# Two diffusion steps of a graph network: probabilities split into 16-bit halves and turned by DMA, the weight applied ahead of the product, another split of the threshold search

**Trace summary.** The page is one execution under the profiler, slowest core; times in us unless marked ns, Lnnn a source line. Parts: engine busy times, 40 slices in busy tenths (PEclk is TensorE's granted clock), DMA queues, the critical chain, the costliest instruction groups (busy, mean ns, idle before and its releaser), DMA issues. The chain is left out here.

```text
span 2940.3 us, 32223 instructions
## 1 busy us (share of the span) xinstructions
PE 2221.7 (76%) x8779; PEld 983.1 (33%) x8779; DVE 1825.3 (62%) x3161; ACT 1300.1 (44%) x1485; POOL 1040.4 (35%) x1869
## 2 busy tenths in 40 slices
PE   4969999886588888887847777756776731999599
PEld 2522222234144444443313333323333310444244
DVE  3159999724687777776398677798767736512211
ACT  2447777513355556664145545534554323510300
POOL 0011111121356555565156665646556322000300
PEclk9979999898589999888868888877988975999799
DMA  5220010021100000000210000000000032420000
GB/s 207 101 69 0 29 29 1 0 96 36 35 21 23 17 24 20 23 20 20 102 70 8 16 8 8 16 8 8 8 9 15 15 125 110 176 75 0 4 25 29
DMA packets 50979, 117.98 MB, mean 40 GB/s; under 512 B 4808, under 2 KB 9800, under 8 KB 46728
## 3 DMA queue, kind: packets, MB, share of 16 engines
q1 hardware_dynamic: 47984, 114.92, 10.8%
q10 hardware_dynamic: 2848, 1.58, 0.2%
HBM read 86.00 MB, written 30.47 MB: 40 GB/s over the span
## 5 line engine op out<-in xcount | busy, mean ns | idle before, releaser
L1030 DVE SCALAR_TENSOR_TENSOR scratch<-arena 128x2048 int8<-128x2048 f32 x185 | 493.5, 2667 | 177.8 <-POOLq L997 177.7
L1207 ACT ACTIVATE scratch<-arena 128x2048 int8<-128x2048 f32 x135 | 269.9, 1999 | 420.0 <-POOLq L991 233.9
L528 DVE SCALAR_TENSOR_TENSOR arena<-arena,scratch 128x1024 f32<-128x1024 f32 x256 | 312.7, 1284 | 38.1 <-ACT arena L505 38.1
L505 ACT ACTIVATE arena<-arena,scratch 128x1024 f32<-128x1024 f32 x256 | 273.1, 1138 | 94.2 <-PE banks L577 84.2
L1297 PE MATMUL banks<-eye,arena 128*128 128x128 f32 x512 | 113.9, 381 | 241.8 <-POOL arena L972 238.0
L1210 ACT ACTIVATE scratch<-arena 128x2048 int8<-128x2048 f32 x135 | 269.7, 1998 | 2.6
L571 PE MATMUL banks<-arena,scratch 128*64 128x512 f32 x1024 | 240.3, 608 | 33.1 <-DVE arena L528 26.4
L1309 PE MATMUL banks<-arena 128*128 128x512 f32 x512 | 235.6, 608 | 0.6 <-ACT arena L1236 0.4
L1317 PE MATMUL banks<-arena 128*128 128x512 f16 x1024 | 229.0, 382 | 0.0
L1274 PE MATMUL banks<-arena 64*128 64x512 f32 x256 | 146.1, 720 | 78.4 <-ACT arena L1215 51.2
L972 POOL TENSOR_TENSOR arena<-arena 128x2048 f32<-128x2048 f32 x32 | 180.0, 5626 | 46.2 <-DVE arena L1101 41.7
(11 more groups left out here) (257 smaller groups left out, 3782.6 us busy)
## 6 DMA issues: line engine op xcount, KB each, us to landing
arena<-in_adj_t SPq DMA_DIRECT2D x16, 1024.0 KB, 4.8
arena<-in_adj SPq DMA_DIRECT2D x16, 1024.0 KB, 7.4
arena<-u_rows SPq DMA_DIRECT2D x4, 2048.0 KB, 9.8
x_rows<-arena SPq DMA_DIRECT2D x8, 1024.0 KB, 4.3
y_rows<-arena SPq DMA_DIRECT2D x32, 256.0 KB, 2.0
arena<-x_rows SPq DMA_DIRECT2D x2, 4096.0 KB, 18.2
arena<-in_x SPq DMA_DIRECT2D x4, 1024.0 KB, 13.7
arena<-in_x SPq DMA_DIRECT2D x1, 4096.0 KB, 16.1
```

The source lines that it names most:

```text
L505: act.activation(weights[:, slot * 4 + q, :], u_all[r % 2][:, q, :], ACT.Exp, bias=bias).then_inc(exp_done, 1)
L528: dve.scalar_tensor_tensor(w, w, d_at(m.dst_floor, t, quad * 4 + q), m.adj_t[:, t, half * HALF:(half + 1) * HALF], ALU.max, ALU.mult).then ...
L1030: chain.link(dve.scalar_tensor_tensor(junk_dve, e, old, e, ALU.is_gt, ALU.mult, accum_out=below))
L1207: act.activation(junk_act, probs[nxt], ACT.Sign, bias=of(nxt, NEG_CUT), accum_out=of(nxt, SIGNS)).then_inc(half_passed, 1)
```

**Timings so far.**

- time, median of 3 runs: 2942.95 us (2942.86 to 2949.89)
- the profiled execution, its span: 2940.3 us
- PE busy: 2221.7 us (76%)
- VectorE (DVE) busy: 1825.3 us (62%)
- ScalarE (ACT) busy: 1300.1 us (44%)
- GpSimd (POOL) busy: 1040.4 us (35%)
- DMA: 117.98 MB, mean 40 GB/s
- first and last sign pass (L1207): 765.4 and 2298.0 us

**Task.**

```python
def _adj_from_feats(Xa, W1, W2, W3):
    logits = (Xa @ W1) @ W2 @ (Xa @ W3).T          # 2048 x 2048
    order = jnp.argsort(-logits, axis=1)
    vals = jnp.take_along_axis(logits, order, axis=1)
    csum = jnp.cumsum(jax.nn.softmax(vals, axis=1), axis=1)
    k_i = jnp.sum(csum < 0.9, axis=1) + 1           # the fewest largest that reach 0.9
    ...                                             # all others to -inf
    return jax.nn.softmax(masked, axis=1)

R = (S + eye) / rowsum                              # S: the 2048 x 2048 adjacency
Xf, Xa, Z = X, X, 0
for s in range(2):
    A = _adj_from_feats(Xa, W1, W2, W3)
    Xf = R @ Xf
    Xa = A @ Xa
    Z = Z + (Xf @ U1s[s] + Xa @ U2s[s])             # U: 512 x 512
Y = X + Z                                           # then a layer norm
```

**Modification.**

- The tile of probabilities is written as a high and a low 16-bit half (ScalarE, then VectorE, 2048 wide each) and both are turned by one DMA transpose of 128 x 4096 values; the spread rows `x` and, in the first step, the product `a` are split and turned in the same way. TensorE does no transposes here any more.
- All products with U and with the turned tile are three products of 16-bit halves. The U are split once at the start of a step.
- The first step also computes `h = a @ U2_1` (u3) and stores it in halves; the second multiplies its probabilities with `h`, so it needs no product with U2.
- A halving is two one-column operations on VectorE behind the pass (three before). The search makes 7 halvings in the first step, 4 of them on ScalarE, and 12 in the second, 6 on ScalarE. The first tile's halvings are split like the others'.
- The arithmetic on equal values (`share`) runs only in the fallback; a row in which a second value equals the cut sends the tile there. GpSimd does no additions over the tile.
- The keys lie on both halves of the partitions, and the logits' four products alternate between them. The ring has two tiles, and the walk is one turn longer.

```diff
-HALVINGS = (8, 12)
-SCALAR_HALVINGS = (4, 5)
+HALVINGS = (7, 12)
+SCALAR_HALVINGS = (4, 6)
+def next_cut(k, evaluations):
+    if k + 1 < evaluations:
+        return halving(k + 1) / halving(k), halving(k + 1)
+    return (1.0 + 1e-6) / halving(k), 1.0
+def split_matmul(pe, out, left, right, first=True, final=True, chunks=range(KT)):
+    terms = [(a, b, k) for a, b in ((0, 0), (0, 1), (1, 0)) for k in chunks]
+    for n, (a, b, k) in enumerate(terms):
+        last = pe.matmul(out, left(a, k), right(b, k), start=first and n == 0, stop=final and n == len(terms) - 1)
+    return last
...
 # sync
+                    sp.dma_start_transpose(turned[:, 1 - lane, :, :], halves.rearrange("p a n -> p (a n)")).then_inc(p_turned, 16)
+                    sp.wait_ge(x_low, t)
...
+                    sp.dma_start_transpose(x_turned, x_halves.rearrange("p a n -> p (a n)")).then_inc(x_landed, 16)
...
 # gpsimd, one scalar halving
+                    pool.wait_ge(half_passed, passes(t + 1, k + 1))
+                    chain.link(pool.tensor_tensor(of(nxt, LACK), of(nxt, SIGNS), nodes, ALU.add))
+                    chain.link(pool.tensor_tensor(of(nxt, LACK), of(nxt, LACK), half, ALU.mult))
+                    chain.link(pool.tensor_tensor(of(nxt, LACK), of(nxt, LACK), cut, ALU.mult))
+                    chain.link(pool.tensor_tensor(of(nxt, LACK), of(nxt, LACK), of(nxt, TARGET), ALU.add))
+                    pool.wait_ge(passed, passes(t + 1, k + 1))
+                    chain.link(pool.tensor_tensor(of(nxt, LACK), of(nxt, LACK), of(nxt, RELUS), ALU.subtract))
+                    pool.sem_inc(lacking_known, 1)
+                    chain.link(pool.tensor_scalar(of(nxt, LACK), of(nxt, LACK), 0.0, enough - lacking, ALU.is_le, ALU.mult))
+                    chain.link(pool.tensor_tensor(of(nxt, LACK), of(nxt, LACK), ratios[:, k + 1:k + 2], ALU.add))
+                    chain.link(pool.tensor_tensor(of(nxt, NEG_CUT), of(nxt, LACK), cut, ALU.mult))
-                if exists(t, -1):
-                    pool.wait_ge(cut_done, t)
-                    pool.tensor_tensor(probs[(lane - 1) % 3], probs[(lane - 1) % 3], spare, ALU.add).then_inc(added, 1)
...
 # vector
+            def low_of_probs(t):
+                dve.wait_ge(p_high, t)
+                dve.scalar_tensor_tensor(halves[:, 1, :], spare, AT_SCALE, halves[:, 0, :], ALU.mult, ALU.subtract).then_inc(p_low, 1)
...
+            def halve(chain, e, cut, target, k, new):
+                enough, lacking = next_cut(k, all_steps)
+                chain.link(dve.scalar_tensor_tensor(junk_dve, e, cut, e, ALU.is_gt, ALU.mult, accum_out=below))
+                chain.link(dve.tensor_scalar(keep, below, target, enough - lacking, ALU.is_ge, ALU.mult))
+                chain.link(dve.tensor_scalar(new, keep, lacking, cut, ALU.add, ALU.mult))
...
+                if here:
+                    dve.wait_ge(searched, passes(t + 1, 0))
+                    search(scalar_steps, scalar_steps + 1)
+                if exists(t, -2):
+                    finish_product(t)
+                if exists(t, -1):
+                    low_of_probs(t)
+                if here:
+                    search(scalar_steps + 1, all_steps - 1)
+                if exists(t, -1):
+                    low_of_spread(t)
                 if exists(t, 2):
+                    row_max(t + 2, lane)
+                if here:
+                    search(all_steps - 1, all_steps)
+                    narrow_to_eight(chain, lane, e, target)
...
+                chain.link(dve.tensor_tensor(surplus, sl, s_above, ALU.subtract))
+                chain.count(dve.scalar_tensor_tensor(flags[:, 0:1], w, 1.5, surplus, ALU.mult, ALU.is_lt))
...
 # scalar
                 if exists(t, 1):
                     act.wait_ge(maxed, t + 2)
+                    wait(act, refined, t)
+                    act.activation(e, ps_logits, ACT.Exp, bias=of(nxt, NEG_MAX), accum_out=of(nxt, TOTAL)).then_inc(exp_done, 1)
+                if exists(t, -1):
+                    act.wait_ge(refined, t)
+                    wait(act, p_turned, 16 * (t - 1))
+                    act.activation(halves[:, 0, :], spare, ACT.Copy, scale=AT_SCALE).then_inc(p_high, 1)
+                evaluate(0)
...
 # tensor
+            def multiply(t, lane):
+                pe.wait_ge(p_turned, 16 * (t + 1))
+                if first_step:
+                    wait(pe, a_low, t)
+                else:
+                    wait(pe, mixed, 2 * t)
+                split_matmul(pe, ps_a, lambda a, j: turned[:, lane, a * NT + j, :], lambda b, j: mix[:, j, b, :],
+                             chunks=range(NT)).then_inc(product, 1)
...
+                if exists(t, -1):
+                    spread_rows(t - 1)
                 if exists(t, 2):
+                    make_logits(t + 2, lane)
+                if first_step and exists(t, -2):
+                    use_product(t - 2)
+                if exists(t, -1):
+                    multiply(t - 1, 1 - lane)
+                    use_spread(t - 1)
```

More of the change, by code:

```diff
@@ L817, in _, with diffuse @@
             multiply(NT - 1, 1)
-def diffuse(nc, m, s, u1, u2, q_in, q_out, xa_rows, xf_rows, y_in, y_out):
-    xa = m.f32(64, NT, D)
+def diffuse(nc, m, s, u_a, u_b, u_c, q_in, q_out, h_rows, xf_rows, y_in, y_out):
+    first_step = s == 0
     xf = m.f16(96, NT, 2, D)
[L837 to L840, removed]
+    keys = m.f32(128 if first_step else 136, N)
+    next_keys = m.f32(136, N)
+    probs = m.f32(144, 2, N)
     spare = m.f32(160, N)
[L842 to L850, removed]
+    halves = m.f16(168, 2, N)
+    turned = m.f16(176, 2, 2 * NT, P)
+    u1 = m.f16(192, 2, KT, D)
+    raw_u = [m.f32(176, KT, D), m.f32(184, KT, D), spare.rearrange("p (k n) -> p k n", k=KT)]
+    if first_step:
+        mix, q_ring = xf, m.f32(94, 2, P)
+        u2, u3 = m.f16(64, 2, KT, D), m.f16(72, 2, KT, D)
+        x_halves, x_turned, a_halves, a_turned, h_halves, result = (m.f16(80, 2, D), m.f16(82, 2 * KT, P), m.f16(84, 2, D),
+                                                                    m.f16(86, 2 * KT, P), m.f16(88, 2, D), m.f32(90, D))
+        qk_weight, q_stage = m.f16(92, 2, KT, P), m.f32(95, P)
+    else:
+        mix, q_ring = m.f16(64, NT, 2, D), m.qk_weight[:, 0:2, :]
+        x_halves, x_turned, result, y_old = m.f16(128, 2, D), m.f16(130, 2 * KT, P), m.f32(132, D), m.f32(134, D)
     junk_dve = m.scratch[:, 0:512].bitcast(I8)
@@ L880, in sem @@
             return ctx.enter_context(nc.semaphore(f"E{s}_" + name))
[L882 to L887, removed]
@@ L894, in diffuse @@
-        z_kept, y_landed, y_done, y_stored = sem("z_kept"), sem("y_landed"), sem("y_done"), sem("y_stored")
-        at_low = sem("at_low")
-        at_ready = at_low if first_step else at_kept
+        u_in, u_high, u_low, mix_in, xf_in, keys_in, ready = (sem("u_in"), sem("u_high"), sem("u_low"), sem("mix_in"), sem("xf_in"),
+                                                              sem("keys_in"), sem("ready"))
+        q_landed = [sem(f"q_landed{k}") for k in range(2)]
+        logits, maxed, max_chain, exp_done, searched = sem("logits"), sem("maxed"), sem("max_chain"), sem("exp_done"), sem("searched")
@@ new lines, in diffuse @@
+        half_passed, passed, pool_chain, lacking_known = sem("half_passed"), sem("passed"), sem("pool_chain"), sem("lacking_known")
+        turn_ready = sem("turn_ready")
+        dve_chain, fallback, refined = sem("dve_chain"), sem("fallback"), sem("refined")
+        p_high, p_low, p_turned, product = sem("p_high"), sem("p_low"), sem("p_turned"), sem("product")
+        spread, x_high, x_low, x_landed, x_stored, x_used = (sem("spread"), sem("x_high"), sem("x_low"), sem("x_landed"), sem("x_stored"),
+                                                             sem("x_used"))
@@ L898, in diffuse @@
         ps_logits = m.bank(0, 4)
-        ps_t, ps_x, ps_z = [m.bank(4), m.bank(5)], m.bank(6), m.bank(7)
+        ps_x, ps_a, ps_z, ps_h = m.bank(4), m.bank(5), m.bank(6), m.bank(7)
         def turns(eng, turn):
[L904 to L918, removed]
+            for t in (-2, -1, 0, 1):
+                turn(t, t % 2)
+            with eng.Fori(0, 6) as g:
+                for k in range(2):
+                    turn(g * 2 + (k + 2), k)
+            for t in range(14, NT + 2):
+                turn(t, t % 2)
         def exists(t, ahead):
             return not isinstance(t, int) or 0 <= t + ahead < NT
+        def passes(tile, k):
+            return tile * scalar_steps + k
@@ L924, in _, with in_lane @@
+        def in_lane(t, lane):
+            return t * 8 + (16 - 8 * lane)
         @block.sync
         def _(sp):
[L926 to L931, removed]
-                    if not first_step:
-                        sp.dma_start(xa, rows(xa_rows)).then_inc(xa_in, 16)
-                        sp.dma_start(xf, xf_rows.rearrange("(t p) a f -> p t a f", p=P)).then_inc(xf_in, 16)
-                    return
-                if exists(t, -1):
```

(249 more changed lines are left out.)

374 lines of the change are left out of this document (106 added, 268 removed).

**After the run.** Slower: a run takes 14.5% more time than it did.

The changed kernel takes 3368.03 us (3365.68 to 3370.85, 4 runs) against 2942.9 us before: 1.1446 times the time, 95% interval 1.1427 to 1.1465, some 425 us slower. First the head of its page: busy time, and the busy tenths of 40 slices of 84 us.

A forecast was written before the change was run, and what follows sets the result against it. The prediction took the scalar search to pace the second diffusion step. Gains of 128 and 90 us, less 10 us for weight splits and drain and 65 us for fallbacks, gave 2943 - 218 + 75 = 2800 us, range 2700 to 2895.

The forecast's parts named there:

- I assume 1.3 more fallbacks of 50 us: Cost term: since every tie now takes the fallback, 1.3 more fallbacks of 50 us were assumed, 65 us given back.
- The second step without fallbacks, put at 43 us a tile: Second diffusion step: six scalar halvings, the exponential, the split and a copy make 43 us, against 51; sixteen tiles gain 128 us.
- 31 and six times 2, 12: Second step's 43 us a tile: six scalar halvings at 4.4 us and about 2 us of POOL links each, plus other work.
- The first step, put at 36 us: First diffusion step: an ordinary tile was taken at 36 us instead of 41.6, gaining 90 us.
- 33 us for ScalarE: First step: ScalarE's share of a tile was put at 33 us, within the 36 us taken.
- about 31 for TensorE: First step: TensorE's share of a tile was put at about 31 us, within the 36 us taken.
- 3 us on top of the larger: First step: 36 us a tile was taken, above ScalarE's 33 us; no separate reason was stated for the margin.
- The DMA turn, put at 10 us and hidden: Both diffusion steps: a 1 MB turn was put at 10 us, twice the plain load's 4.8, staying hidden.
- the strongest way to a slower kernel: DMA turn at 45 us: some 63 and 60 us a tile, whole about 3,500 us; slower was given 0.09.

**Why the prediction was wrong.**

The forecast was 2800 us, faster by 5%. Its gains were worked out from the old profile; the number of fallbacks was assumed. The change takes 3368 us.

**Main cause: each of the 16 tiles of the second step goes into the fallback, because a second value equals the cut.** Before, equal values were shared out in the ordinary path and one tile fell back. With the test made never true the changed kernel took 2658.7 us, so the fallbacks cost some 709 us; with the keys of the second step made distinct and the test left alone it took 2663.0 us with not one fallback, so equal columns are what fires it; with the tie test alone added to the old kernel that took 3559 us instead of 2936 us.

**The step that failed** is the sentence "I assume 1.3 more fallbacks of 50 us". The price was near: a fallback fills 53 us of VectorE and adds 89.1 - 45.3 = 43.8 us to the pace of a tile. The count was 15 more, not 1.3. The forecast gave this number no row and no reason. The reference speaks against it: a row whose largest probability alone reaches 0.9 keeps a single value, its weight becomes 1, and its result is a copy of one input row. Two rows that keep the same one become the same row, with the same key, and every row of the second step then sees two equal logits; the test fires where the cut falls on such a pair. That such rows are where the equal columns come from is read from the reference; shown is that unequal keys end the fallbacks. In the first step the input rows differ, and there was no fallback. Since a tile falls back if one of its 128 rows does, few such rows suffice. With 15 fallbacks in place of 1.3 the sum would have been 2800 - 65 + 15 x 50 = 3485 us, on the right side; most of the way back to 3368 is the price (43.8 and not 50 us) and the first step, which gained more.

**The second step without fallbacks, put at 43 us a tile, came near**: 45.3 us with the fallback taken out, paced by the six scalar halvings, for which VectorE waits 11.3 us a tile. The mechanism was right; that the number is so close is part luck. In 400 us of that kernel's second step ScalarE is busy 256.0 us and waits 146.1 us for GpSimd, by tile 29.0 and 16.6 us, where the sum had 31 and six times 2, 12.

**The first step, put at 36 us, took 31.0 us** ((1258.48 - 793.50) / 15; 40.8 before). It gained 147 us and not 90. The sum had 33 us for ScalarE, about 31 for TensorE, and 3 us on top of the larger. In 420 us of this step (total, times, longest):

```profile
ACT scratch L1220 <- POOLq L1008: 84.3, 37, 4.2
...
PE banks L166 <- ACT arena L1250: 31.7, 13, 6.1
```

The 33 us counted a wait for GpSimd in each of four halvings; the first has its cut ready, and 84.3 us in 13 tiles are 6.5 us a tile and not 8. TensorE is the fullest engine: it is busy 388.3 of these 420 us, 28.7 us a tile, and its only wait is the 31.7 us for a copy by ScalarE. So the pace came out at the 31 us put for TensorE, and the 3 us on top were not needed. No run takes work from TensorE alone, so that it sets this pace is argued and not shown.

**The DMA turn, put at 10 us and hidden, landed in 6.7 us.** TensorE waits for it in the second step's tiles, but in the kernel of 2658.7 us it does so too (185.1 us in all). As the strongest way to a slower kernel it was the wrong one to name; the profile's 302.8 us of TensorE waits on DMA would have misled in the same way after the run. TensorE's longest wait is for the exponential, the exponential waits for VectorE's branch, and VectorE is busy 896.5 us in 1000 of the second step and waits for no other engine.

**What the change's other parts are worth**: with ties shared out in the ordinary path again, and the halves, the DMA turns, the early weight and the new split of the search kept, the kernel took 2799.4 us, 4.7% faster than before.

**What to carry to other kernels.**

A branch that depends on data is priced by how often it is taken, and no row of the old profile shows how often a new test will fire; work it out from what the reference does to the values, stage by stage, above all where one stage copies rows that the next compares. A tile of 128 rows takes the slow path if one row does, so a test that is rare by row can be certain by tile. If the path before kept cheap arithmetic for a case, ask what makes that case common before moving it away: here some 3 us a tile in the path were exchanged for 44 us a tile of the second step beside it.

**What the runs showed of the hardware.**

GpSimd's one-column operations, on which each scalar halving waits, take 0.19 us, or last until a VectorE pass with two inputs in SBUF that is under way has ended. From the changed kernel with its test made never true, VectorE and GpSimd (start, duration):

```profile
1699.40 2.29 DVE L1099 MAX8 norm<-arena 128x8 f32<-128x2048 f32 x1
...
1702.53 2.35 DVE L1104 SCALAR_TENSOR_TENSOR arena<-arena,norm 128x2048 f32<-128x2048 f32 x1
```

```profile
1699.82 0.19 POOL L1005 TENSOR_TENSOR stats<-stats,norm 128x1 f32<-128x1 f32 x1
1700.09 0.19 POOL L1006 TENSOR_TENSOR stats<-stats 128x1 f32<-128x1 f32 x1
1702.54 0.19 POOL L997 TENSOR_TENSOR stats<-stats,norm 128x1 f32<-128x1 f32 x1 [2.26 <-ACT scratch L1220]
1702.81 2.12 POOL L998 TENSOR_TENSOR stats<-stats,norm 128x1 f32<-128x1 f32 x1
```

L998 starts 0.28 us behind L1104, a VectorE pass with two inputs in SBUF, and ends at 1704.93, 0.05 us behind it; L997, which starts only 0.01 us behind L1104, still takes 0.19 us, and so do L1005 and L1006 beside the MAX8, which reads one. The Trainium skill states this in "SBUF — State Buffer", section "SBUF: two separate sides": of a VectorE operation with two SBUF inputs and a GpSimd operation that reads SBUF, the one that starts first holds a shared pair of ports for its whole duration, and the other is blocked. The trace agrees with it for L998 and the MAX8.

A DMA transpose of 128 x 4096 16-bit values (1 MB) landed in 6.7 us and kept SP's sequencer 4.84 us; one of 256 KB landed in 3.0 us and kept it 1.23 us:

```profile
L967 SPq DMA_TRANSPOSE arena<-arena x32: 1231/1233/1264, 817.4 to 2786.4; - x32
...
DMA to landing us min/median/max: 3.0/3.0/4.1
```

The larger is 1,049 KB in 6.7 us, 157 GB/s. The Trainium skill, "DMA: Bandwidth & Descriptors", section "Latency and other measured facts", has 261 GB/s for one kernel with a non-contiguous middle dimension, and some 350 to 400 GB/s for the contiguous case. From the two sizes here, 786 KB more in 3.7 us, comes 212 GB/s beyond the fixed part; both measured rates are lower than the page's, and for this kernel the measured ones hold.

TensorE's granted clock was 0.63 of full speed in the second step after the change, a mean between its two levels, where TensorE stands idle some 54 us ahead of a tile's logits (2.4 GHz is full speed, 1.2 GHz the other level); it was 0.85 before the change and 0.76 with the fallback taken out. The kernel at 0.76 takes 45.3 us a tile and the one at 0.85 took 54.6, so the clock isn't what sets this step's time.
